# Adding the output bias of the roll layer with one-row matmuls in TensorE in place of GpSimd adds

**Trace summary.** The page is one execution under the profiler, slowest core; times in us unless marked ns, Lnnn a source line. Parts: engine busy times, 40 slices in busy tenths (PEclk is TensorE's granted clock), DMA queues, the critical chain, the costliest instruction groups (busy, mean ns, idle before and its releaser), DMA issues. The chain is left out here.

```text
span 1424.2 us, 26943 instructions
## 1 busy us (share of the span) xinstructions
PE 1121.5 (79%) x7504; PEld 899.4 (63%) x7519; DVE 636.8 (45%) x1796; ACT 435.8 (31%) x1128; POOL 556.8 (39%) x763
## 2 busy tenths in 40 slices
PE   7479999996797818998988995186888853999990
PEld 5257777775693217998887885044555532988980
DVE  0534445554379966433333332476787531000002
ACT  1134444451231003443333432132343311333320
POOL 0153233320062056776666763777770001111104
PEclk9789999997596558999999998577887855999995
DMA  4100000000200044767777774333330003354334
GB/s 164 33 1 1 0 0 0 0 1 1 88 1 0 0 142 134 212 190 212 186 210 214 235 203 127 104 102 104 104 96 8 15 12 135 115 167 168 111 103 129
DMA packets 80673, 136.36 MB, mean 96 GB/s; under 512 B 16818, under 2 KB 58548, under 8 KB 78164
## 3 DMA queue, kind: packets, MB, share of 16 engines
q0 software_dynamic: 18096, 49.44, 13.9%
q1 hardware_dynamic: 29956, 55.62, 12.1%
q10 hardware_dynamic: 32544, 30.42, 6.2%
HBM read 190.22 MB, written 36.05 MB: 159 GB/s over the span
## 5 line engine op out<-in xcount | busy, mean ns | idle before, releaser
L1094 POOL DMA_INDIRECT x_x<-m_x_rows,x_idx x200 | 200.2, 1001 | 104.5 <-issue 56.9
L1117 PE MATMUL x_pup<-x_xt,x_w 128*128 128x128 f32 x1600 | 216.5, 279 | 19.0 <-DMA x_w<-in_experts 14.5
L1117 PEld LDWEIGHTS x_pup<-x_xt,x_w 128*128 128x128 f32 x1600 | 197.6, 194 | 24.7 <-ACT x_xt L1148 12.9
L1328 POOL DMA_INDIRECT rl_y<-m_y_rows,rl_idx x136 | 133.0, 978 | 40.2 <-issue 39.8
L1188 DVE TENSOR_TENSOR x_hid<-x_gate,x_pup 128x128 f32<-128x128 f32 x200 | 57.5, 287 | 202.8 <-PE x_pdown L1126 153.7
L1148 ACT ACTIVATE x_xt<-x_pturn 128x256 f32<-128x256 f32 x200 | 76.8, 384 | 187.4 <-PE x_pturn L1107 184.5
L418 POOL TENSOR_TENSOR wa_kheads<-wa_kT,cst 128x544 f32<-128x544 f32 x64 | 70.0, 1098 | 159.8 <-PE wa_scores L497 111.8
L1126 PE MATMUL x_pdown<-x_w,x_hid 128*128 128x256 f32 x400 | 121.1, 385 | 14.3 <-DVE x_hid L1188 14.3
L1869 PE MATMUL x_pup<-x_xt,m_w 128*128 128x128 f32 x768 | 91.7, 278 | 9.1 <-DMA x_b<-in_b 7.9
L1946 DVE TENSOR_TENSOR x_y<-x_pdown,x_b 128x256 f32<-128x256 f32 x24 | 10.2, 425 | 197.5 <-PE x_pdown L1881 197.5
L1869 PEld LDWEIGHTS x_pup<-x_xt,m_w 128*128 128x128 f32 x768 | 90.1, 194 | 13.0 <-issue 12.3
(11 more groups left out here) (224 smaller groups left out, 1943.7 us busy)
## 6 DMA issues: line engine op xcount, KB each, us to landing
x_w<-in_experts SPq DMA_DIRECT2D x200, 384.0 KB
m_w<-in_w SPq DMA_DIRECT2D x48, 1024.0 KB
m_y_rows<-x_y ACTq DMA_DIRECT2D x224, 128.0 KB, 1.7
x_x<-m_x_rows,x_idx POOLq DMA_INDIRECT x224, 4.2
patches<-in_patches SPq DMA_DIRECT2D x4, 864.0 KB, 10.6
x_b<-in_b SPq DMA_DIRECT2D x24, 128.0 KB
m_x_rows<-xn SPq DMA_DIRECT2D x1, 2176.0 KB, 11.2
rl_y<-m_y_rows,rl_idx POOLq DMA_INDIRECT x136, 2.8
```

Of the source, the lines that this page charges most:

```text
L1094: nc.gpsimd.indirect_dma_start(x[:, s, :], None, x_rows, bass.IndirectOffsetOnAxis(ap=idx[:, s:s + 1], axis=0))\
L1117: mm = nc.tensor.matmul(pup[:, s % 2, m * P:(m + 1) * P], w[:, s, (m * DC + c) * I0:(m * DC + c + 1) * I0], xt[:, s, c * P:(c + 1) * P], s ...
L1328: nc.gpsimd.indirect_dma_start(y[:, t % YR, kk, :], None, y_rows, bass.IndirectOffsetOnAxis(ap=idx[:, n:n + 1], axis=0))\
```

**Starting point.**

| what | value |
|---|---|
| median of 3 runs (lowest to highest) | 1425.76 us (1423.21 to 1432.36) |
| the profiled execution | 1426.03 us, span 1424.2 us |
| busy over the span: TensorE, VectorE, ScalarE, GpSimd | 1121.5, 636.8, 435.8, 556.8 us |
| stretch 1000 to 1026 us: TensorE, VectorE, ScalarE, GpSimd busy; granted clock | 21.95, 21.12, 9.87, 20.47 us; 0.82 |
| stretch 1078 to 1104 us: the same | 22.97, 20.17, 10.02, 1.41 us; 0.83 |
| idle of VectorE before line 1609 (9 adds) | 40.2 us for TensorE (8 times), 14.3 us for GpSimd (once) |

**Reference program.**

```python
h = h + _L1_attn_ref(_layernorm(h), W_A, W_V, W_O, b_O)

def _L1_attn_ref(x, W_A, W_V, W_O, b_O):
    z = softmax(einsum('bse,he->bsh', x, W_A) * SCALING, axis=1)
    zp = transpose(z, (0, 2, 1))
    i, j = arange(S)[:, None], arange(S)[None, :]
    roll = zp[:, :, (i - j) % S] * (j <= i)
    v = einsum('bse,fe->bsf', x, W_V).reshape(B, S, H, D)
    out = einsum('bhij,bjhd->bihd', roll, v).reshape(B, S, E)
    return einsum('bse,fe->bsf', out, W_O) + b_O
```

**Modification.** The bias is loaded as one row in place of a copy on every partition. In `project`, a matmul of a row of 128 ones with the bias row opens the accumulation of each tile, and the products with W_O go on top of it. GpSimd's bias adds, their semaphore and VectorE's wait for it are gone, so GpSimd only gathers. The two fillers between `invert(g2, 1)` and `project` are left out.

```diff
--- before.py
+++ after.py
@@ -97,7 +97,7 @@
         cst = sb("cst", [P, a["consts"].shape[1]])
         logit1 = sb("logit1", [P, NT, E1])
         late = dict(w_a=sb("late_w_a", [P, DC, H]), w_v=sb("late_w_v", [P, DC, D]), w_o=sb("late_w_o", [P, DC, D]),
-                    b_o=sb("late_b_o", [P, D]), wr=sb("late_wr", [P, DC, E1]), br=sb("late_br", [P, E1]))
+                    b_o=sb("late_b_o", [1, D]), wr=sb("late_wr", [P, DC, E1]), br=sb("late_br", [P, E1]))
         x_rows_1 = nc.dram_tensor("m1_x_rows", (T, D), fp32).ap()
         k.update(stage_sems=[], h=h, xn=xn, xT=xT, cst=cst, sb=sb, logit1=logit1, late=late, x_rows_1=x_rows_1)
 
@@ -1064,7 +1064,7 @@
                 late = k["late"]
                 for name in ("w_a", "w_v", "w_o", "wr"):
                     sp.dma_start(late[name][:, :, :], a[name]).then_inc(late_in, 16)
-                sp.dma_start(late["b_o"][:, :], a["b_o"].broadcast_to([P, D])).then_inc(late_in, 16)
+                sp.dma_start(late["b_o"][:, :], a["b_o"]).then_inc(late_in, 16)
                 sp.dma_start(late["br"][:, :], a["br"].broadcast_to([P, E1])).then_inc(late_in, 16)
                 for n in range(1, ROUNDS):
                     for s in range(R):
@@ -1274,6 +1274,7 @@
         idx = sb("idx", [P, NT * K0], u32)
         y = sb("y", [P, YR, K0, D])
         eps = sb("eps", [P, 1])
+        ones = sb("ones", [1, P])
         stats, mv = (sb(n, [P, 2, NT, w]) for n, w in (("stats", 6), ("mv", 2)))
         std, rstd, shift = (sb(n, [P, 2, NT]) for n in ("std", "rstd", "shift"))
         z = sb("z", [H, GI, S])
@@ -1294,10 +1295,10 @@
         plog = po[:, GC:GC + NT * E1]
         (indexed, set_up, added, in_measured, out_measured, rooted, scaled, normed, turned, turn_moved, z_done, z_moved,
          z_shifted, exped, z_normed, z_turned, zt_moved, zf_done, zf_moved, v_done, v_moved, forwarded, terms, multiplied,
-         inverted, out_moved, projected, proj_added, logits, rows_out, chain, biased) = sems(
+         inverted, out_moved, projected, proj_added, logits, rows_out, chain) = sems(
             nc, k, "rl", "indexed set_up added in_measured out_measured rooted scaled normed turned turn_moved z_done "
             "z_moved z_shifted exped z_normed z_turned zt_moved zf_done zf_moved v_done v_moved forwarded terms multiplied "
-            "inverted out_moved projected proj_added logits rows_out chain biased")
+            "inverted out_moved projected proj_added logits rows_out chain")
         y_in = ring_sems(nc, k, "rl_y_in", YR)
         with nc.Block() as block:
 
@@ -1313,13 +1314,8 @@
             def _(pool):
                 nc.gpsimd.tensor_copy(idx[:, :], r["slot"][:, :, :].rearrange("p t k -> p (t k)")).then_inc(indexed, 1)
                 nc.gpsimd.memset(eps[:, :], EPS).then_inc(set_up, 1)
+                nc.gpsimd.memset(ones[:, :], 1.0).then_inc(set_up, 1)
                 pool.wait_ge(indexed, 1)
-
-                def add_bias(t):
-                    pool.wait_ge(normed, turn_at["in", t] + 1)
-                    nc.gpsimd.tensor_tensor(h[:, t, :], h[:, t, :], late["b_o"][:, :], ALU.add).then_inc(biased, 1)
-
-                BEHIND = 7
                 for t in range(NT):
                     if t >= YR:
                         pool.wait_ge(added, (t - YR + 1) * K0)
@@ -1328,10 +1324,6 @@
                         nc.gpsimd.indirect_dma_start(y[:, t % YR, kk, :], None, y_rows,
                                                      bass.IndirectOffsetOnAxis(ap=idx[:, n:n + 1], axis=0))\
                             .then_inc(y_in[t % YR], 16)
-                    if t >= BEHIND:
-                        add_bias(t - BEHIND)
-                for t in range(NT - BEHIND, NT):
-                    add_bias(t)
 
             @block.tensor
             def _(pe):
@@ -1403,9 +1395,10 @@
                     if m:
                         pe.wait_ge(proj_added, m)
                     for s, t in enumerate(ts):
+                        nc.tensor.matmul(pr[:, s, :], ones[:, :], late["b_o"][:, :], start=True, stop=False)
                         for c in range(DC):
                             mm = nc.tensor.matmul(pr[:, s, :], aT[:, c, t * P:(t + 1) * P], late["w_o"][:, c, :],
-                                                  start=(c == 0), stop=(c == DC - 1))
+                                                  start=False, stop=(c == DC - 1))
                     mm.then_inc(projected, 1)
 
                 def fill(g, n):
@@ -1421,6 +1414,7 @@
                     for _ in range(n):
                         nc.tensor.matmul(pz[:, :], r["before_b"][:, :], filler, start=True, stop=True)
 
+                pe.wait_ge(set_up, 2)
                 filler = r["chosen_b"][:, :, :].rearrange("p t e -> p (t e)")[:, 0:512]
 
                 def choose(t):
@@ -1463,7 +1457,6 @@
                         forward_mix(g1)
                     if has2:
                         invert(g2, 1)
-                        fill(g1 + 1, 2)
                     for m, ts in pairs_out(g2):
                         project(g2, m, ts)
 
@@ -1527,7 +1520,7 @@
                     nc.scalar.activation(zf[:, g % 2, :, :, :].rearrange("f r b m -> f (r b m)"), pz[0:NF, GI * H:3 * GI * H],
                                          ACT.Copy).then_inc(zf_moved, 1)
 
-                act.wait_ge(set_up, 1)
+                act.wait_ge(set_up, 2)
                 for i in range(STEPS):
                     g1, g2, g3 = i - 1, i - 2, i - 3
                     has1, has2 = 0 <= g1 < NG, 0 <= g2 < NG
@@ -1605,7 +1598,6 @@
 
                 def add_projected(m, ts):
                     dve.wait_ge(projected, m + 1)
-                    dve.wait_ge(biased, ts[-1] + 1)
                     nc.vector.tensor_tensor(h[:, ts[0]:ts[-1] + 1, :], h[:, ts[0]:ts[-1] + 1, :], pr[:, 0:len(ts), :],
                                             ALU.add).then_inc(proj_added, 1)
```

**Predicted.** It took a VectorE-TensorE loop of 26 us per two-tile step as the bound in the roll layer. Terms -9.3 - 7 - 1 + 12 - 1 gave about -6 us: 1420 us, 8 times in 10 between 1409 and 1429.

**Outcome.** Run time went up by 1.9%.

The changed kernel takes 1453.76 us (median of 10 runs, 1446.61 to 1457.48) against 1425.14 us for the kernel before: a ratio of 1.019, with an interval of 1.0163 to 1.0218. It is slower, by about 28 us. The profiled execution took 1450.23 us, with a span of 1448.4 us.

What follows compares the result with a forecast made beforehand.

Steps and rivals of the forecast that it cites:

- The clock term: TensorE at 962 to 976 us: a shorter idle stretch should give back some clock, a gain of 1 to 2 us.
- The price of the records themselves: Projection, on the loop: four bias records per pair take about 1.6 us; seven and a half further pairs make 12 us.
- The stall: VectorE's 14.32 us wait, until 973.46, for a GpSimd bias add behind later gathers; its removal gains 9.3 us.
- The collisions of GpSimd's adds with VectorE: VectorE's combines: about 0.75 us for each of some nine later adds on the looped part, a gain of 7 us.
- Both gains together: The removed stall, 9.3 us, and the removed collisions of GpSimd adds with VectorE, 7 us; 16 us gained.
- The fillers: Two fillers end about where the projection starts; losing them gives at most 1 us.
- the strongest way to a slower kernel: Without fillers, step ends run at lower clock; with bias records 3 us in each of eight steps: 1434 us; slower 0.05.
- the loop that sets every step: Roll layer: VectorE adds, multiplies, combines, hands on; TensorE inverts and projects while VectorE idles; 26 us per two tiles.

**Why the prediction was wrong.**

It forecast 1420 us; the kernel takes 1453.76 us.

**The main cause.** The bias matmuls are one row high, and they stand in the projection, which follows the second inversion of a step. With them there, TensorE's clock came back to 2.4 GHz 14 to 17 us after a projection began (at 1003.5 us for the one from 986.5 us), where it had come back after 2 to 4 us in the kernel before (at 999.4 us for the one from 995.85 us). From 960 to 1060 us the granted clock was 0.65 on the mean instead of 0.80, and a step took 30.16 us instead of 25.55 us. With the same matmuls made 128 rows high (the bias spread over 128 rows with weights of 1/128), with order, count and columns kept, the kernel took 1425.9 us, and the granted clock was 0.85: the height, with the other weights that it asks for, is worth about 28 us, which is the whole loss. Most of that goes with the clock. A smaller part is the projection itself: at 1.2 GHz throughout it takes 6.37 us with the one-row matmuls and 5.48 us with the full-height ones, because next to a one-row matmul the weight loads are not hidden behind the matmuls before them. Over the eight projections of tile pairs that is about 7 us, an estimate.

**The step that failed.** The prediction priced the bias as four more trace records for each pair of tiles, by the time of the eight records of the projection beside them, 1.6 us, and put the clock down as a gain of 1 to 2 us because TensorE would idle less. It gave the one-row records themselves no effect on the clock. The traces show that less idling is not enough: between 992 and 1003 us of the changed kernel TensorE was busy for 10.51 of 11.00 us, and the clock stayed at 1.2 GHz. The clock term was not a gain of 1 us but a loss of about 20 us (an estimate: the 28 us of the height less the 7 us of the longer projections). The Trainium skill, "TensorE: Matmul & The Clock Gate", section "What's actually happening", says that the clock is throttled by default and that activity releases it, by how busy the engine has been. The traces agree that it falls in a wait (in the kernel before at about 1016.5 us, with TensorE busy for 0.00 of the 1.50 us from 1015.5 us); that being busy is enough they do not bear out.

**The price of the records themselves** was about right for full height, where the bias matmuls cost 10.4 us against a kernel without any bias; 12 us were forecast. For the one-row form it was too low: at 1.2 GHz the projection takes 3.78 us without a bias, 5.48 us with full-height and 6.37 us with one-row bias matmuls, so the four records add 1.7 us or 2.6 us where 1.6 us were forecast. The matmul by itself shows no difference: at the head of a projection two records of 256 columns take 1.22 us at 1.2 GHz with one row or with 128. The Trainium skill, "TensorE: Matmul & The Clock Gate", section "Why this matters for your kernels", says that a single matmul of 32 rows takes as long as one of 128, which fits that.

**The stall.** VectorE's wait of 14.32 us for a GpSimd add was forecast to give 9.3 us. From the first combine to the first add of a projection, the time fell from 81.25 to 72.63 us: 8.6 us.

**The collisions of GpSimd's adds with VectorE** were forecast to give 7 us. They were real (a combine of 4.97 us became 4.14 us), but with the fillers gone from both kernels a step fell only from 25.33 to 24.95 us when the adds went and nothing took their place: 2.3 us over six steps. Both gains together were 11.1 us (1426.61 us with the adds and without the fillers, 1415.55 us with neither adds nor bias); 16 us were forecast.

**The fillers.** The two fillers are the bfloat16 matmuls ahead of the projection that the change leaves out. The prediction named their loss as the strongest way to a slower kernel, with a lower clock as the means: the right means, with the wrong source. The kernel before without the two fillers took 1426.61 us, 0.9997 of its time with them, and with the fillers put back the changed kernel still took 1451.22 us.

**What is left open.** Why the one-row matmuls delay the rise is not settled. No run separates their height as such from the weight loads that are no longer hidden and make the projection longer. Issued once, ahead of both tiles, instead of once ahead of each, the kernel took 1431.1 us; ahead of the first inversion, where the clock then fell sooner, 1428.44 us, the same within the noise. Both also halve the number of bias matmuls, so place and number are not told apart. Nor is a one-row matmul needed for a late rise, and a single late rise need not cost time: the forward transform behind the projection ran at 1.2 GHz from end to end in three of seven steps without any bias, and in two of seven of the kernel before without its fillers, and without a bias a step with a late rise took 25.56 us, one without 25.46 us. The loss in the changed kernel goes with a pattern that repeats in nearly every step, about 10 us at 2.4 GHz and 20 us at 1.2 GHz; the rises at 972.8, 1003.5, 1034.2 and 1064.9 us are about as far apart (30.7 us) as its steps are long (30.6 us).

**What to carry to other kernels.**

Before work is moved into TensorE, look at the granted clock of the stretch that it lands in and at what stands before each rise; if the kernel hovers between the two levels, a matmul that uses few rows can cost far more than its own records, as it did here. A bias as a matmul can be made full height (here 1425.9 us against 1453.76 us, and the projection was shorter with it, not longer), and that is the form to try first. A stall taken off the path is worth little if its replacement is put on the loop that sets every step: 11.1 us gained here, 10.4 us given back even in the good form.

**What the runs showed of the hardware.**

- Equal duration, unequal effect on the clock: at the head of a projection two bias records took 1.22 us at 1.2 GHz with one row and with 128 rows, and the forward transform behind the projection ran at 1.2 GHz from end to end in seven of seven steps with one row (5.33 us for six records) and took 3.09 us or less in seven of seven with 128 rows.
- A one-row matmul between matmuls of 128 rows lost the overlap of the weight loads: the load behind it began 0.65 us after the end of the loads before it, where behind a bias matmul of 128 rows it ran beside the matmul, and the projection took 6.37 us instead of 5.48 us at 1.2 GHz.
- The clock can fall while TensorE is busy throughout: with the one-row matmul ahead of the first inversion the granted clock went from 1.00 to 0.50 between 998 and 1000 us, with TensorE busy 2.00 of 2.00 us in that stretch and in those on either side.
- A forward transform of 68 rows, 5.33 us without a gap, did not bring the clock back in any step of the changed kernel.
